# Cross-attention and routed FFN on one core: gathers one tile further ahead, matmuls in place of the routing arithmetic, and two PSUM banks each for transposed probabilities and for units

## The diff under test

There are two psT banks, not one, and two proj banks, not three; the second operand bank of the FFN's output (psY) is psT[1] instead of proj[2]. The plan's numbers are others. R3 is filled and copied in its own turn and its last step may fall into the next one; WO0 and WO1 are one unit in one bank, which waits for each fourth of its input by itself. In the tail the arithmetic for `ends`, `starts` and the expert table is left out: counts are compared per partition, a matmul makes the prefix, another the table. ACT issues one GELU in the tail, after the exponential. GpSimd's gathers run one tile further ahead of the scatters, and the drain after the copy `keep_g` is a semaphore wait before the gather.

```diff
-SUMS = ["R0", "R1", "R2"]
-OUT = ["R3", "WO0", "WO1"]
+SUMS = ["R0", "R1", "R2", "R3"]
+OUT = ["WO"]
...
-UB = 3
-TB = 1
+UB = 2
+TB = 2
...
             def gather_x(w):
                 if w >= 2:
                     pool.wait_ge(xt_filled, 2 + w - 1)
+                    pool.wait_ge(g_kept, w - 1)
...
                 G.tensor_copy(gkeep[:, w], xg[w % 2][:, D:]).then_inc(g_kept, 1)
-                pool.drain()
...
-            for w in range(2):
+            for w in range(3):
                 keep_g(w)
                 gather_x(w + 2)
             pool.wait_ge(stored, 16 * (B + 1))
             for w in range(WORK):
-                if w + 2 < WORK:
-                    keep_g(w + 2)
-                if w + 4 < AHEAD:
-                    gather_x(w + 4)
+                if w + 3 < WORK:
+                    keep_g(w + 3)
+                if w + 5 < AHEAD:
+                    gather_x(w + 5)
                 scatter_y(w)
...
                 if u == "RS":
                     exp_gap(tail_turn())
+                    nc.scalar.activation(scratch[:], gap[:], ACT.Gelu_apprx_tanh)
...
+                if t.b == B:
+                    V.tensor_tensor(mine[:], own, carry[:], ALU.mult)
+                    dve.drain()
+                    V.tensor_reduce(count[:], mine[:], AX.X, ALU.add)
+                    dve.drain()
+                    V.tensor_tensor(active[:], nth, count[:], ALU.is_lt)
+                    V.tensor_tensor(active16[:], nth, count[:], ALU.is_lt).then_inc(active_ready, 1)
...
-                elif u[:2] == "WO":
-                    q = int(u[2])
-                    pe.wait_ge(o_ready, IC * t.b)
+                elif u == "WO":
                     for c in range(IC):
-                        last = mm(bank[:, 0:D], oT[:, c, q * P:(q + 1) * P], wo[:, c], start=(c == 0), stop=(c == IC - 1))
+                        pe.wait_ge(o_ready, IC * (t.b - 1) + c + 1)
+                        for q in range(QT):
+                            last = mm(bank[:, q * D:(q + 1) * D], oT[:, c, q * P:(q + 1) * P], wo[:, c],
+                                      start=(c == 0 and q == 0), stop=(c == IC - 1 and q == QT - 1))
...
+                if u == "LZ":
+                    pe.wait_ge(active_ready, 1)
+                    mm(prefix, tri16, active16[:], start=True, stop=True).then_inc(prefix_ready, 1)
                 fill(t, u, None)
...
+            pe.wait_ge(listed_ready, 1)
+            mm(psX32[0:1, AHEAD:2 * AHEAD], expert, wcol[:], start=True, stop=True)
+            mm(psX32[:, 0:AHEAD], lists[:], wcol[:], start=True, stop=True).then_inc(lists_turned, 1)
```

More of the change, by code:

```diff
@@ L36 @@
 WEXP = 2 * (KC * FF + FC * D)
-TABLES = {"ident": P, "iota": E, "upto": E * E, "tiles16": PER, "works": AHEAD,
-          "nth": 1, "own": E, "padcol": 1, "tok": QT, "sel": E, "lowrow": 1, "eps": 4, "nhalf": 4}
+TABLES = {"ident": P, "iota": E, "tiles16": PER, "works": AHEAD,
+          "nth": 1, "expert": 1, "own": E, "padcol": 1, "tok": QT, "sel": E, "lowrow": 1, "eps": 4, "nhalf": 4}
 SX, SW, SH = 64.0, 64.0, 32.0
@@ L48 @@
 PLAN = {
[6 rows of a table removed]
[6 rows of a table added]
 LATE_PLAN = dict(PLAN, **{
-    "RX": (9.5, 9.5, None), "RS": (13.25, None, 12.75), "GT": (17.5, None, 18.5)})
+    "RX": (9.75, 9.75, None), "RS": (13.25, None, 12.75), "GT": (18.0, None, 18.0)})
 TASKS = {
-    "stats": 0.75, "xhat": 3.0, "route": 5.0, "xn": 7.25,
-    "gap": 12.0, "weigh": 16.0, "sums": 5.5}
+    "stats": 1.5, "xhat": 2.75, "route": 6.0, "xn": 9.25,
+    "gap": 13.25, "weigh": 15.25, "sums": 4.75}
 LATE_TASKS = dict(TASKS, **{
-    "route": 6.75, "xn": 8.5, "gap": 14.5, "weigh": 14.5})
-SPLITS_AT = [2.5, 12.0]
+    "route": 7.25, "xn": 8.5, "gap": 14.5, "weigh": 15.75})
+SPLITS_AT = [2.75, 12.75]
+LATE_STEPS = [1.75, 4.75, 7.75, 8.0, 8.75, 9.75, 11.5, 11.75, 12.0, 12.75, 12.75, 14.75, 15.25, 17.0, 18.0, 18.0]
 VALUES = ["V2", "V3"]
 NEXT = ["TX", "TC", "Q0", "Q1", "L0", "L1", "X0", "X1", "X2", "X3", "V0", "V1"]
-SUMS = ["R0", "R1", "R2"]
-OUT = ["R3", "WO0", "WO1"]
+SUMS = ["R0", "R1", "R2", "R3"]
+OUT = ["WO"]
 ROUTE = ["RX", "RS", "GT"]
@@ L81 @@
 LAST_AT = planned(LATE_PLAN, VALUES, LISTED, OUT, SUMS, ROUTE)
-TAIL_AT = [(u, 0) for u in ("R3", "LS", "WO0", "WO1", "RX", "RS", "GT", "LZ")]
+TAIL_AT = [(u, 0) for u in ("WO", "LS", "RX", "RS", "GT", "LZ")]
 SB = 3
 PB = 3
-UB = 3
-TB = 1
+UB = 2
+TB = 2
 OB = 1
@@ L129, in evacuated_at @@
     def evacuated_at(self, s, engine):
-        return [u for u in sorted(self.units, key=self.index) if self.plan()[u][engine] == s]
+        late = self.previous() if self.has_prev else None
+        spilt = [(late, u) for u in late.units if late.plan()[u][engine] == s + LAST_STEP] if late else []
+        return spilt + [(self, u) for u in sorted(self.units, key=self.index) if self.plan()[u][engine] == s]
     def previous(self):
@@ L181 @@
                + [(E - 2, n) for n in range(4)] + [(E - 1, n) for n in range(4)])
-LATE_STEPS = [2, 3, 6, 7, 8, 9, 10, 11, 12, 13, 14, 15, 16, 17, 18, 18]
 def splits_due(t, s):
@@ L192, in splits_due @@
         return [(1 + it, 2 * j + n) for n, at in enumerate(SPLITS_AT) if at == s]
-    return [split for at, split in zip(LATE_STEPS, LATE_SPLITS) if at + 0.75 == s]
+    return [split for at, split in zip(LATE_STEPS, LATE_SPLITS) if at == s]
 def staged(e):
@@ L282, in build @@
         ident, iota, tiles16 = (table[n] for n in ("ident", "iota", "tiles16"))
-        works, nth, own, padcol, tok, sel, lowrow, epsT, nhalf = (
-            table[n] for n in ("works", "nth", "own", "padcol", "tok", "sel", "lowrow", "eps", "nhalf"))
-        upto = table["upto"].rearrange("p (a b) -> p a b", a=E)
+        works, nth, expert, own, padcol, tok, sel, lowrow, epsT, nhalf = (
+            table[n] for n in ("works", "nth", "expert", "own", "padcol", "tok", "sel", "lowrow", "eps", "nhalf"))
         wr = sb("wr", [P, KC, E])
@@ L320, in build @@
         egap = sb("egap", [P, QT])
+        scratch = sb("scratch", [P, QT])
         den = sb("den", [P, QT])
@@ L336, in build @@
         room = xn[:].rearrange("p q d -> p (q d)")
[L337 to L343, removed]
         etab = sb("etab", [P, AHEAD], I32)
         passed = room[:, 0:QT * TOPK * PER].rearrange("p (n t) -> p n t", n=QT * TOPK)
[L346 to L349, removed]
+        mine = sb("mine", [P, E])
+        count = sb("count", [P, 1])
+        active = sb("active", [P, 1])
+        active16 = sb("active16", [P, 1], F16)
         wcol = sb("wcol", [P, AHEAD])
@@ L361, in build @@
         psX32 = proj[tail_turn().bank("LZ")][:]
+        prefix = proj[tail_turn().bank("GT")][:, 0:1]
         psX = [t[:].bitcast(F16)[:, 0:2 * D] for t in proj[0:2]]
@@ L417, in build @@
         listed_ready = sem("listed_ready")
+        active_ready = sem("active_ready")
+        prefix_ready = sem("prefix_ready")
         lists_turned = sem("lists_turned")
@@ L697, in planned_here @@
             def planned_here(t, s):
-                for u in t.evacuated_at(s, 1):
-                    evacuate(t, u)
+                for owner, u in t.evacuated_at(s, 1):
+                    evacuate(owner, u)
                 if t.has_prev and s == t.tasks()["gap"]:
@@ L754, in _ @@
             gcols = gkeep.rearrange("p w e -> p (w e)")
-            act.wait_ge(tables_ready, 1)
             def gelu(w, i):
@@ L777, in _ @@
             xt_out(1, 2)
+            act.wait_ge(tables_ready, 1)
             gelu(0, 0)
@@ L913, in evacuate @@
                 nxt = 1 - t.parity
-                if u not in ("Q0", "Q1", "L0", "L1", "X0", "X1", "X2", "X3", "V1", "R0", "R1", "R2", "R3", "WO0", "WO1", "RS", "GT", "LS", "LZ"):
+                if u not in ("Q0", "Q1", "L0", "L1", "X0", "X1", "X2", "X3", "V1", "R0", "R1", "R2", "R3", "WO", "RS", "GT", "LS", "LZ"):
                     return
@@ L934, in evacuate @@
                     c = int(u[1])
-                    of = t.b - (c == IC - 1)
+                    of = t.b
                     dve.wait_ge(pv_done, STEPS // 2 * of + 2 * c + 2)
@@ L938, in evacuate @@
                     V.tensor_tensor(oT[:, c], psO[c % 2][:, 0:N], oT[:, c], ALU.mult).then_inc(o_ready, 1)
-                elif u[:2] == "WO":
-                    tile = x_all[:, QT * (t.b - 1) + int(u[2]), :]
-                    freed(t, u, V.tensor_tensor(tile, bank[:, 0:D], tile, ALU.add))
+                elif u == "WO":
+                    tiles = x_all[:, QT * (t.b - 1):QT * t.b, :]
+                    freed(t, u, V.tensor_tensor(tiles, bank[:].rearrange("p (q d) -> p q d", q=QT), tiles, ALU.add))
                 elif u == "RS":
@@ L964, in planned_here @@
                     xhat_in(t.b + 1, nth_in)
-                for u in t.evacuated_at(s, 2):
-                    evacuate(t, u)
+                for owner, u in t.evacuated_at(s, 2):
+                    evacuate(owner, u)
                 for c in range(IC):
@@ L1034, in _ @@
             t = tail_turn()
-            evacuate(t, "R3")
```

(19 more changed lines are left out.)

## What the kernel has to compute

```python
# x, ctx: (8, 256, 256); 8 heads of 64; E = 8 experts, 2 per token, hidden size 1024
xn, ln = layer_norm(ctx), layer_norm(layernorm(x))      # keys: 256 of ctx, 256 of x
q = ln @ Wq
k, v = [rope(xn @ Wk), ln @ Wk], [xn @ Wv, ln @ Wv]
x = x + softmax(q k^T / 8) v @ Wo
xf = layernorm(x)
weights = softmax over the two largest of (xf @ Wr + br)
x = x + sum_e weights_e * (gelu(xf @ W1[e] + b1[e]) @ W2[e] + b2[e])
```

## Where the time went without the edit

| what | value |
|---|---|
| median of three runs | 730.98 us |
| the profiled execution's own time | 729.56 us |
| its span | 727.5 us |
| PE / DVE / ACT / POOL busy over the span | 86% / 64% / 56% / 28% |
| PE busy in 280 to 330 us (a middle turn) | 47.98 of 50 us |
| PE busy in 405 to 440 us (end of last turn, tail), clock 0.63 | 17.97 of 35 us |
| PE busy in 440 to 460 us (tail), clock 0.50 | 3.67 of 20 us |
| PE busy in 560 to 660 us (FFN), clock 1.00 | 90.55 of 100 us |

### One profiled run, no edit

One profiled execution on the slowest core, in us unless ns is written; L12 is line 12 of the kernel. 1 busy time (PEld: TensorE's weight loads), 2 busy tenths in 40 slices (PEclk: granted clock), 3 DMA queues, 4 the chain that ended last, 5 costly groups with the idle time before them and its releaser, 6 DMA issues.

```text
span 727.5 us, 18532 instructions
## 1 busy us (share of the span) xinstructions
PE 622.4 (86%) x6318; PEld 485.1 (67%) x6319; DVE 467.0 (64%) x1129; ACT 407.0 (56%) x998; POOL 204.2 (28%) x243
## 2 busy tenths in 40 slices
PE   1979989999999999999997552699998998989985
PEld 0647667576675776767764441588787887878874
DVE  4658568868688687686877756455555455455551
ACT  3387576675765766657667720454455444554552
POOL 2221211201312112013100000344445444454453
PEclk9999999999999999999998755799999999999999
DMA  8501010011011100110265110122222222222222
GB/s 280 175 30 59 1 60 29 2 59 31 1 59 31 59 30 2 60 31 1 59 204 173 60 58 30 37 33 43 37 43 44 37 37 44 43 37 43 37 44 29
DMA packets 32323, 39.55 MB, mean 54 GB/s; under 512 B 5904, under 2 KB 28256, under 8 KB 32256
## 3 DMA queue, kind: packets, MB, share of 16 engines
q1 hardware_dynamic: 23328, 27.71, 11.7%
q0 software_dynamic: 7584, 10.66, 9.0%
q10 hardware_dynamic: 1360, 0.53, 0.3%
HBM read 29.51 MB, written 9.64 MB: 54 GB/s over the span
## 4 chain that ended last, share of the span: by engine, by line
issue 58%; POOLq 15%; PE 12%; DMA 9%; POOL 1%; ACT 1%; DVE 1%; ACTq 0%; DVEq 0%; SPq 0%
DMA early<-xrows,wcol 8%; PE psO L1303 7%; POOLq L602 4%; POOLq L558 4%; POOLq L534 2%; POOLq L551 2%; PE psS L1290 1%; POOL early L601 1%; POOLq L564 1%; PE proj L1278 1%; ACT early L774 1%; PE proj L1303 1%; PE psO L1299 1%; POOLq L537 1%; DMA tables<-in_tables 1%
## 5 line engine op out<-in xcount | busy, mean ns | idle before, releaser
L1132 PE MATMUL proj<-weights 128*128 128x256 f16 (+1 forms) x960 | 139.2, 297 | 3.7 <-POOL weights L553 3.7
L719 ACT ACTIVATE early<-psS,negmax 128x512 f32<-128x512 f32 x128 | 88.0, 687 | 65.4 <-DVE negmax L988 65.1
L1132 PEld LDWEIGHTS proj<-weights 128*128 128x128 f16 x960 | 91.1, 99 | 42.8 <-issue 12.3
L1107 DVE TENSOR_SCALAR early<-early 128x512 f16<-128x512 f32 x78 | 35.5, 455 | 102.2 <-ACT early L765 98.7
L714 ACT ACTIVATE early<-psT 128x512 f32<-128x512 f32 x128 | 76.5, 597 | 43.9 <-PE psT L1232 41.4
L1232 PE MATMUL psT<-tables,early 128*128 128x128 f32 x512 | 82.1, 284 | 7.5 <-ACT early L714 7.5
L1290 PE MATMUL psS<-early 128*128 128x128 f16 x1416 | 86.8, 221 | 0.0
L988 DVE TENSOR_REDUCE negmax<-psS 128x1 f32<-128x512 f32 x128 | 82.0, 682 | 4.9 <-PE psS L1221 4.6
L1290 PEld LDWEIGHTS psS<-early 128*128 128x128 f16 x1416 | 83.4, 99 | 1.1
L765 ACT ACTIVATE early<-psS,b1cur 128x128 f32<-128x128 f32 x236 | 67.3, 370 | 28.8 <-PE psS L1290 28.7
L1232 PEld LDWEIGHTS psT<-tables,early 128*128 128x128 f32 x512 | 58.7, 143 | 29.9 <-issue 19.8
(11 more groups left out here) (157 smaller groups left out, 950.6 us busy)
## 6 DMA issues: line engine op xcount, KB each, us to landing
stage<-in_W SPq DMA_DIRECT2D x24, 512.0 KB, 3.7
weights<-in_W SPq DMA_DIRECT2D x4, 1024.0 KB, 6.7
xrows<-xhl SPq DMA_DIRECT2D x8, 256.0 KB, 2.2
out<-x_all SPq DMA_DIRECT2D x8, 256.0 KB, 2.6
x_all<-in_x SPq DMA_DIRECT2D x1, 1792.0 KB, 10.3
weights<-in_ctx SPq DMA_DIRECT2D x1, 1792.0 KB, 14.8
weights<-in_Wkv SPq DMA_DIRECT2D x2, 512.0 KB, 6.5
early<-xrows,wcol POOLq DMA_INDIRECT x41, 3.0
```

The costliest lines, as they stand in the source:

```text
L719: nc.scalar.activation(p[:, s % PB], psS[s % SB][:], ACT.Exp, bias=negmax[:, s:s + 1], accum_out=rowsum[:, t.parity, q, hh:hh + 1]).then_i ...
L1132: last = mm(out, left[:, a, c], right[:, b, c], start=(n == 0 and c == 0), stop=(n == 2 and c == KC - 1))
```

## On the chip

The edit saved 3.2% of the run time.

The changed kernel takes 706.5 us, the median of four runs (705.44 to 709.99), against 730.69 us for the kernel before in the same runs: ratio 0.9677, 95% interval 0.964 to 0.9714. The profiled execution took 705.56 us, with a span of 703.7 us against 727.5. The span falls by 23.8 us. It is cut here at two places that both traces have: the row maximum of the first two softmax steps of the last turn, and the first W1 product of the FFN.

The account below looks back on a forecast made before the run. PE was taken to pace the FFN and middle turns, chained small DVE and PE operations the tail. 731 less 17.5 (FFN), 4.5 (output projection), 3 (routing), 1 (GELU table) and 2 (last turn) gave 703 us, range 695 to 712.

Parts of the forecast that it names:

- The FFN gains 17.5 us: FFN: PE's waits for gathered rows and the down product, 20.7 us, nearly go; minus 17 to 18, summed as 17.5.
- the 3 us of new waits: FFN: 3 us taken back from the 20.7 us of waits, for new small ones.
- The cause given for it: FFN, GpSimd: the late gather stands behind the scatter; issued before it, it can start some 5 us or more earlier.
- The 2.4 us between copy and gather: FFN, GpSimd's loop: named with the scatter and the copy as what the late gather stands behind.
- The output projection in the tail gives 4.5 us: Tail: 6.05 us behind the last part of its input becomes the last fourth, about 1.5 us; minus 4.5.
- The routing arithmetic gives 3 us: Tail: 5.5 us from last list matmul to turning of lists becomes 1.2, four new operations cost 1; minus 3.
- The last turn gives 2 us: Last attention turn, where PE is half idle: minus 2 us.
- The GELU table gives up to 1 us: Tail: the GELU table loads off the path; up to 1 us gained.
- The turns and the start sum to 0: Attention: possible gains and losses in the turns, with perhaps 1 us lost at the start, summed to 0.
- The balance that was argued: Middle turns: second bank for transposed probabilities wins at most 2 us a turn; two unit banks can lose as much.
- The loss from two unit banks: Turns: two unit banks instead of three can lose as much as 2 us a turn where fills await late evacuations.
- The slower outcome that the prediction weighed, 735 us: Turns: fills wait for evacuations, PE stalls some 4 us in each of eight; 735 us; slower by over 0.2%: 0.03.

## Afterwards

### Why the prediction was right in the whole and not in its parts

The forecast was 703 us, 695 to 712; the time is 706.5, against 730.69 before. The main cause of the outcome is GpSimd's loop in the FFN. With its two edits alone (gathers one tile further ahead; a wait on the copy in place of the drain) the kernel took 706.57 us against 729.89, and PE's busy share of 560 to 660 us rose from 90.55 to 100.00.

- **The FFN gains 17.5 us because PE's waits for gathered rows, and for the product behind them, nearly go (20.7 us, 3 kept back for new waits).** Right in mechanism, undersized: 23.4 us. From the first W1 product to the end of PE's last matmul the kernel became 27.6 us shorter. PE's idle time there, 22.2 us, went to nothing, so the 3 us of new waits never came. Its busy time for the same matmuls fell from 235.3 to 229.9 us; the granted clock did not rise (0.99 before, 0.97 after), and what made the busy time fall was not tested. Against this stand 4.1 us behind the last matmul that the prediction did not count. In all five traces without the drain the span ends 7.5 to 7.7 us after the start of the last scatter, in the three with it 4.5 or 4.6. Why is open.
- **The cause given for it: the gather stands behind the scatter, and goes ahead of it.** This was half of it. Moving the gathers ahead with the drain kept gained 8.0 us, replacing the drain with the old order kept gained 10.4, both together 23.3, some 5 us more than the sum. With the drain, GpSimd's round stays above PE's 5.84 us a tile, 6.11 us on average over its first ten and 6.52 later, so a better order alone cannot bring PE to its pace. With the old order, a gather waits for a scatter that waits for a down product. Each edit alone leaves the other limit standing. The 2.4 us between copy and gather were named as a part of the way to the gather, and only the order was credited with a gain; without the drain they are 0.76.
- **The output projection in the tail gives 4.5 us.** From the start of the last PV product (420.47; 427.73) to the end of the output projection 15.4 us became 9.8: 5.6. Of these, 4.9 are the step that was named: behind the last part of its input 6.05 us of product became 1.13.
- **The routing arithmetic gives 3 us.** From the last list matmul to the turning of the lists 5.51 became 1.24, a gain of 4.3, as sixteen small operations of DVE are gone (the text on the change counts fifteen). But from the end of the output projection to that list matmul 13.7 became 14.9 us: the two batch statistics and the residual now come after one joint product, and the four new operations stand in the chain. And from the turning of the lists to the first W1 product 7.33 became 8.43. Together these three give 2.0, where 3 were forecast.
- **The last turn gives 2 us.** From its start to the last PV product 48.6 became 47.65: 0.9.
- **The GELU table gives up to 1 us.** The load of 1.28 us stood at 465.33, between the first W1 product and the first GELU; it now runs at 446.46, and the first GELU starts 2.89 us after the first W1 product instead of 4.17. The gain lies inside the FFN's stretch; that stretch is as short without it (241.1 us with GpSimd's edits alone), so no time is shown for it.
- **The turns and the start sum to 0.** This step failed: they cost 8.2 us by the start of the last turn. The first softmax step came 1.5 us later (34.88; 36.39), the first turn grew from 46.25 to 47.73 us, the second from 49.21 to 49.74, and each of the five after it from 48.31 to 49.24. With three unit banks and one for transposed probabilities put back under the new plan, the first step came at 34.88 again, a middle turn took 49.05, and the last turn started 1.8 us earlier. So 6.4 of the 8.2 us belong to the rest of the new plan. Which part of it costs them (the numbers, or the joined output projection) was not taken apart. (With GpSimd's edits alone, which leave the start untouched, the first step came at 35.55, so 0.7 of the 1.5 can be scatter.) The balance that was argued, a gain from the second bank for transposed probabilities against a loss from the missing unit bank, does not exist: taking that second bank away left the turns as they were, and the time at 705.71 us.
- **The loss from two unit banks is about as small as PE's idle 2 us a turn.** That bound does not hold. PE's idle time bounds what can be won, not what can be lost. In the kernel before, with its old plan, two unit banks and two for transposed probabilities cost 52.5 us, up to 9.3 a turn (57.58 us against 48.30). The new plan, which comes with other numbers and a joined output projection, kept the loss near 1 us a turn; that it does so by leaving more room between a unit's evacuation and the next fill of its bank is likely from PE's waits on late evacuations in the old one, and was not tested by itself. The slower outcome that the prediction weighed, 735 us, was even mild for the banks by themselves.

That the total came close is luck in part: a loss of 8.2 us in the turns that it had put at nothing stood against a gain in the FFN that was 6 us larger than it had counted.

### What to carry to other kernels

Where an engine with a short list of instructions feeds the busy one, write down its round per tile with every drain in it and compare it with the busy engine's round, before crediting a change of order. A limit by the length of a round and a limit by a chain of dependences can stand at the same place; removing either alone then shows less than half of what both give (here 8.0 and 10.4 us against 23.3). A schedule planned for a number of buffers is part of that number: changing the buffers without the plan can cost many times what changing them with it does (here 52.5 us against some 8).

### What the runs showed of the hardware

- **A drain on GpSimd behind an indirect scatter waits about as long as the scatter's transfer.** With the drain, the next gather started 4.64 and 4.77 us after the start of the scatter (order changed) and 4.75, 4.54 and 4.70 us after it (kernel before), over copies of 0.93 to 1.37 us; without it, 2.97. The scatters' median from issue to landing was 3.8 us in these stretches, and the profile names the scatter's transfer as the releaser in the run with the changed order. That the drain waits for the landing itself is inferred from this. It is not a matter of scatters only. Before the first scatter, the kernel before has a copy that ends at 463.96 and the next gather at 466.33, 3.55 us after the start of the gather in flight; without the drain the same gather starts 0.76 us after the copy.
- **Where the program drops these drains, its end is longer.** From the start of the last scatter to the end of the span 7.6 us pass in the changed kernel and 7.5 with only the drain replaced, against 4.5 in the kernel before and 4.5 with only the order changed. No run shows what happens in these 3 us.
- **A gather that meets a DVE copy of a large 16-bit tile takes up to twice as long.** The mean of all gathers went from 1112 to 1991 ns. The gather at 582.64 lasts 2.12 us and ends at 584.76, 0.11 us after the DVE copy from 583.42 to 584.65; the gather at 460.74, with no such copy beside it, took 0.97. In the rounds around it all gathers end 0.11 to 0.13 us after such a copy. The Trainium skill, SBUF — State Buffer, section SBUF: two separate sides, says that GpSimd and a DVE operation in a 2-port mode take a shared pair of ports as an exclusive lock for the whole instruction. That this copy is in such a mode no row says; the ends 0.11 us apart agree with such a lock. In the changed kernel it cost no time between 480 and 680 us, as PE was busy throughout. With the drain kept and the gathers moved ahead it did: as the gathers grew from 1.08 to 1.58 us, GpSimd's rounds grew from 6.11 to 6.52.
- **The same meeting explains most of the 1.1 us lost before the first W1 product.** The second gather there took 1.89 us (457.89 to 459.78) beside a DVE copy that ended at 459.67, where it took 0.98 before. From the turning of the lists to the first W1 product the two traces with the long gather take 8.26 and 8.43 us, the six with the short one 7.33 to 7.60; the latter include the changed kernel with other bank counts, at 7.58 and 7.60. So whether the gather meets the copy can differ between kernels with the same tail.
